# A two-layer decoder on one core: another order of the parts in the decoder group

## The edit

The same parts stand in `SHORT_ORDER` in another sequence; nothing else is changed, and each part executes the same instructions.

```diff
--- before.py
+++ after.py
@@ -1377,21 +1377,21 @@
 
 
 SHORT_ORDER = (
-    "R.statA0 R.rstdA R.statA1 T.k1 T.v1 T.ctx2 R.normA T.s0 T.ctx3 R.xaT0 T.load3 T.e0 T.s1 R.xaT1 T.e1 T.keep T.pt0 "
-    "T.e2 R.change0 T.k2 T.e3 R.mix0 R.mix1 T.s2 R.mix2 T.ah0 T.pt1 R.scan_max0 R.kvr0 T.load2 R.scan_max1 T.pt2 T.s3 "
-    "T.e4 R.rec0 R.kvr1 R.kvr2 R.kvr3 R.kvr4 R.kvr5 T.pt3 T.e5 T.ah1 T.e6 T.ah2 R.rec1 T.av0 T.e7 R.rec2 T.k3 T.catT0 "
-    "T.s4 R.exp_decay R.soft_r R.scan_sum0 T.pt4 R.log_sum T.wo0 T.e8 R.scan_sum1 T.statD0 T.pt5 T.e9 T.s5 R.rec3 "
-    "R.rec4 R.rec5 T.ah3 R.rec6 R.rec7 T.rstdD0 R.rec8 R.rec9 R.rec10 T.pt6 T.normD0 T.s6 T.scale0 T.e10 T.pt7 R.rec11 "
-    "R.exp_quad T.e11 R.log_den T.ah4 T.ah5 T.xs0 R.scan_aa0 T.pt8 R.scan_aa1 T.av1 R.rec12 T.e12 R.rec13 T.v2 R.rec14 "
-    "R.rec15 R.exp_cost R.rec16 T.pt9 T.clip0 T.v3 R.rec17 T.quant0 T.pt10 R.wr0 R.wr1 T.xqT0 R.statB0 R.statB1 "
-    "T.catT1 R.ctx0 R.ctx1 R.rstdB T.lin0 R.normB T.statE0 T.wo1 T.statD1 T.e13 T.s7 T.pt11 R.change1 T.ah6 R.xbT0 "
-    "R.xbT1 T.rstdD1 R.remix0 T.e14 T.ah7 T.ah8 T.normD1 T.pt12 T.scale1 T.av2 T.pt13 T.xs1 T.clip1 T.rstdE0 T.normE0 "
-    "T.pt14 R.kc0 T.e15 R.kc1 T.quant1 R.kc2 R.remix1 R.kc3 T.xqT1 T.catT2 T.lin1 T.statE1 R.load1 T.store0 T.wo2 "
-    "T.ah9 T.statD2 T.normD2 T.scale2 T.rstdD2 T.xs2 R.kc4 R.kc5 T.ah10 T.clip2 T.pt15 T.ah11 T.rstdE1 T.normE1 "
-    "R.gate0 T.quant2 R.kc6 T.av3 T.xqT2 R.kc7 T.catT3 T.lin2 T.statE2 T.wo3 T.store1 T.rstdD3 R.gate1 T.statD3 "
-    "R.soft_gate T.normD3 T.scale3 R.vc0 T.xs3 R.statC0 T.rstdE2 R.exp_gate T.store2 T.clip3 T.quant3 R.vc1 T.normE2 "
-    "R.statC1 T.xqT3 R.k0 R.normC T.lin3 R.rstdC R.v0 T.statE3 R.x4T0 R.x4T1 R.load0 T.rstdE3 T.store3 R.q0 T.normE3 "
-    "R.q1"
+    "T.load2 R.statA0 R.statA1 T.k1 R.normA T.s0 R.rstdA T.ctx2 R.mix0 R.mix1 T.keep T.load3 T.s1 R.change0 R.xaT0 "
+    "R.mix2 R.xaT1 T.e0 T.e1 T.v1 R.scan_max0 T.k2 T.pt0 T.s2 R.scan_max1 R.kvr0 R.kvr1 R.kvr2 R.kvr3 T.e2 R.rec0 "
+    "R.kvr4 R.kvr5 T.ah0 T.e3 R.load1 R.rec1 R.rec2 T.pt1 T.pt2 T.s3 T.ah1 R.exp_decay R.scan_sum0 T.pt3 R.scan_sum1 "
+    "T.e4 T.ah2 T.ctx3 T.av0 R.rec3 R.log_sum T.pt4 T.catT0 R.rec4 R.rec5 R.load0 T.wo0 T.e5 R.rec6 T.e6 R.rec7 "
+    "T.rstdD0 T.statD0 T.v2 R.rec8 T.normD0 R.soft_r R.rec9 R.rec10 T.s4 T.k3 T.scale0 R.rec11 R.scan_aa0 R.scan_aa1 "
+    "T.e7 R.rec12 R.exp_quad T.pt5 T.xs0 T.pt6 T.ah3 R.rec13 T.s5 R.rec14 T.clip0 T.e8 R.rec15 T.e9 R.log_den T.pt7 "
+    "R.rec16 T.quant0 T.ah4 R.rec17 T.pt8 T.ah5 T.e10 T.e11 T.av1 T.v3 R.exp_cost T.s6 T.xqT0 T.pt9 R.wr0 R.wr1 "
+    "R.statB0 T.catT1 R.statB1 T.e12 T.lin0 R.normB T.e13 T.statE0 R.rstdB T.wo1 T.statD1 T.pt10 T.ah6 T.s7 R.remix0 "
+    "R.xbT0 R.xbT1 T.rstdD1 R.change1 T.ah7 R.ctx0 T.ah8 T.normD1 T.pt11 T.scale1 T.xs1 T.pt12 T.pt13 T.e14 T.clip1 "
+    "T.e15 T.av2 R.kc0 T.quant1 R.remix1 R.kc1 R.kc2 R.kc3 T.normE0 T.rstdE0 T.xqT1 R.kc4 T.catT2 T.rstdD2 T.lin1 "
+    "T.statE1 T.wo2 T.pt14 T.statD2 T.normD2 T.ah9 R.gate0 T.rstdE1 T.ah10 T.store0 T.ah11 T.pt15 T.scale2 T.xs2 "
+    "T.clip2 T.normE1 R.kc5 R.kc6 T.quant2 T.av3 T.xqT2 R.kc7 T.catT3 T.lin2 T.statE2 T.store1 R.gate1 T.wo3 T.statD3 "
+    "R.soft_gate T.rstdE2 T.rstdD3 T.normD3 T.scale3 R.vc0 T.xs3 R.statC0 T.clip3 T.normE2 T.quant3 R.vc1 R.statC1 "
+    "R.k0 R.exp_gate R.ctx1 R.rstdC R.normC T.xqT3 T.store2 R.v0 T.lin3 T.statE3 R.x4T0 R.x4T1 T.rstdE3 T.store3 R.q0 "
+    "R.q1 T.normE3"
 ).split()
```

## The program it belongs to

```python
x = _layernorm(x + _L0_attn_ref(x, ...)); x = _layernorm(x + _L0_xattn_ref(x, ctx_1024, ...))
x = _layernorm(x + _L0_ffn_ref(x, ...))                       # 64 experts
x = _layernorm(x + _L1_attn_ref(x, ...))                      # "R" below
x = _layernorm(x + _L1_xattn_ref(x, ctx_1024, ctx_1024, mask_B_ik0, ...))   # "T" below
x = _layernorm(x + _L1_ffn_ref(x, ...))                       # "T" below

# _L1_attn_ref
xa = _ln(x, ln1_g, ln1_b); xp = _shift(xa)
k, v, r = mixes of xa and xp @ Wk, Wv, Wr
wkv = _wkv(w, u, k, v)                    # a scan over the 112 tokens
x1 = x + jax.nn.sigmoid(r) * wkv
xb = _ln(x1, ln2_g, ln2_b); xpb = _shift(xb)
kc = jnp.square(jax.nn.relu(xck @ Wck.T)) # 1024 wide
out = x1 + jax.nn.sigmoid(xcr @ Wcr.T) * (kc @ Wcv)
# _L1_xattn_ref: 16 heads of 16 channels; keys beyond valid_lens (69 here) are masked
out = softmax(q @ k.T / 4) @ v @ Wo
# _L1_ffn_ref
out = mxfp4_pseudo_quant(x) @ mxfp4_pseudo_quant(weight).T + bias
```

## Where the time went without the edit

| What | Value |
|---|---|
| time, median of three | 3029.09 us |
| the profiled execution's own time | 3046.51 us |
| its span | 3044.8 us |
| instructions | 48894 |
| PE busy in the span | 2579.8 us (85%) |
| DVE busy | 1750.5 us (57%) |
| ACT busy | 1257.2 us (41%) |
| POOL busy | 390.3 us (13%) |
| granted clock, mean | 0.91 |

### Profiler output for the unedited kernel

The page is one execution under the profiler, slowest core; times in us unless marked ns, Lnnn a source line. Parts: engine busy times, 40 slices in busy tenths (PEclk is TensorE's granted clock), DMA queues, the critical chain, the costliest instruction groups (busy, mean ns, idle before and its releaser), DMA issues. The chain is left out here.

```text
span 3044.8 us, 48894 instructions
## 1 busy us (share of the span) xinstructions
PE 2579.8 (85%) x14958; PEld 2093.9 (69%) x14958; DVE 1750.5 (57%) x3790; ACT 1257.2 (41%) x2905; POOL 390.3 (13%) x278
## 2 busy tenths in 40 slices
PE   6888898859999999999999997347878778787786
PEld 4566666558888888888888885235656556565565
DVE  1222223245666666666666664547686776867765
ACT  2332332234444444444444441426455464554543
POOL 0000000121111111111111110021211212212120
PEclk9999999879999999999999998577989889898797
DMA  5222222002222222222222223300000000000000
GB/s 147 66 65 65 65 65 59 29 25 79 78 78 78 78 78 78 78 78 78 78 78 78 78 76 83 92 0 14 20 2 18 4 15 19 2 18 6 14 10 8
DMA packets 170892, 157.98 MB, mean 52 GB/s; under 512 B 32899, under 2 KB 164493, under 8 KB 170797
## 3 DMA queue, kind: packets, MB, share of 16 engines
q1 hardware_dynamic: 166700, 153.29, 19.2%
q10 hardware_dynamic: 4096, 3.67, 0.4%
HBM read 82.44 MB, written 7.34 MB: 29 GB/s over the span
## 5 line engine op out<-in xcount | busy, mean ns | idle before, releaser
L903 PE MATMUL experts_bank<-experts_w,experts_slotsT 128*128 128x256 f32 x2048 | 479.3, 379 | 0.9 <-DMA experts_bias<-in_L_ffn_b 0.8
L903 PEld LDWEIGHTS experts_bank<-experts_w,experts_slotsT 128*128 128x128 f32 x2048 | 382.4, 190 | 52.7 <-DMA experts_bias<-in_L_ffn_b 1.2
L1049 DVE SCALAR_TENSOR_TENSOR mixed<-mixed,experts_rescale,experts_bank 112x257 f32<-112x257 f32 x512 | 234.4, 475 | 233.5 <-PE experts_bank L913 233.2
L913 PE MATMUL experts_bank<-experts_y,experts_combineT 128*112 128x257 f32 x1024 | 286.7, 386 | 4.2 <-DMA experts_y<-experts_y_mixed 3.4
L872 PE MATMUL experts_bank<-experts_phi,x2T 128*112 128x128 f32 x2048 | 252.9, 279 | 37.1 <-DMA experts_phi<-in_L_ffn_phi 36.4
L872 PEld LDWEIGHTS experts_bank<-experts_phi,x2T 128*112 128x112 f32 x2048 | 243.3, 182 | 45.6 <-issue 39.5
L883 PE MATMUL experts_bank<-experts_dispatch,X 112*128 112x128 f32 x2048 | 259.9, 278 | 3.9 <-POOL experts_dispatch L1064 3.9
L883 PEld LDWEIGHTS experts_bank<-experts_dispatch,X 112*128 112x128 f32 x2048 | 254.8, 194 | 11.5 <-POOL experts_dispatch L1064 4.2
L1064 POOL TENSOR_TENSOR experts_dispatch<-experts_dispatch,experts_factors 112x1024 f32<-112x1024 f32 x48 | 112.1, 2364 | 1028.1 <-DVE experts_factors L1021 1028.1
L1038 DVE TENSOR_TENSOR experts_y_mixed<-experts_bank,experts_bias 128x512 f32<-128x512 f32 x256 | 176.2, 688 | 112.9 <-PE experts_bank L903 99.8
L927 ACT ACTIVATE experts_slotsT<-experts_bank 128x512 f32<-128x512 f32 x256 | 152.9, 597 | 172.4 <-PE experts_bank L883 172.4
(11 more groups left out here) (312 smaller groups left out, 4433.5 us busy)
## 6 DMA issues: line engine op xcount, KB each, us to landing
experts_y<-experts_y_mixed SPq DMA_DIRECT2D x1024, 64.0 KB, 2.0
experts_w<-in_L_ffn_W SPq DMA_DIRECT2D x16, 1024.0 KB, 5.6
attn_key_scale<-in_x SPq DMA_DIRECT2D x32, 448.0 KB, 9.2
attn_ctx_rows<-in_ctx SPq DMA_DIRECT2D x8, 1500.0 KB
experts_bias<-in_L_ffn_b SPq DMA_DIRECT2D x16, 512.0 KB, 6.4
attn_bias<-in_fside_BxSxS SPq DMA_DIRECT2D x8, 656.2 KB, 19.5
short_ctx_rows<-in_ctx SPq DMA_DIRECT2D x32, 128.0 KB, 2.4
attn_x_in<-in_x SPq DMA_DIRECT2D x8, 448.0 KB, 11.0
```

The source lines that it names most:

```text
L903: last = nc.tensor.matmul(bank[:, i * D:(i + 1) * D], slotsT[:, k, (2 * pair + i) % HELD, n, :], w[:, n, k, :], start=(k == 0), stop=(k == ...
L913: nc.tensor.matmul(outs.banks[j % 2][0:S, 0:D + 1], combineT[:, j, :], y[:, Y_HOME[j // 8], j % 8, :], start=True, stop=True).then_inc(out ...
L1049: nc.vector.scalar_tensor_tensor(sums, sums, rescale[:, j:j + 1], outs.banks[j % 2][0:S, 0:D + 1], ALU.mult, ALU.add).then_inc(outs.moved, 1)
```

## Measured

The kernel now needs 0.64% less time.

The kernel after took 3010.94 us (median of five, 3009.49 to 3017.67) beside 3030.67 us for the kernel before (median of five, 3029.01 to 3036.19): a ratio of 0.9936, with a 95% interval of 0.9920 to 0.9952, so it is faster by 0.64%.

What follows compares the result with a forecast made beforehand. It took a turn as a stretch bound by DVE and ACT, then a longer one bound by PE. Seven turns at 2.5 us less give 17.5 us, first and last level: 3029 - 17 = 3012 us, range 2986 to 3040 us.

Steps and rivals of the forecast that it cites:

- 2.5 us off each of seven turns: Turns of both layers: of PE's 9.4 us wait about 2.5 us come off each, 7 x 2.5 = 17.5 us.
- PE waiting 9.4 us a turn: PE's largest wait, for ACT's move of a transposed group, while ACT stands 4.2 us before `exp_quad` and 5.9 before `log_den`.
- The second reason of the prediction: `ah0`, `pt1`, `pt2`, `s3` and `ctx3` are left for PE until the recurrence has begun, where it idled; no separate size.
- ACT's wait at `log_den`: In the recurrence, two groups and two moves ahead instead of one group: the 5.9 us wait falls by 3 to 4 us.
- The wait at `exp_quad`: In the recurrence's functions, ACT stands 4.2 us a turn for `rec10` ahead of `exp_quad`; no gain was counted.
- ACT's new wait for `statD0`: `rstdD0` makes ACT wait for `statD0`, which stands among the recurrence's steps; a loss without its own size.
- the reduction of `s3` on DVE: `s3` goes onto DVE inside the stretch that DVE bounds; a loss without its own size.
- `xqT0` in PE's way: PE must pass `xqT0` before `pt9` and `wr0`; a loss without its own size.
- the prediction's rival: Added DVE work delays `rec17` by more than PE gains: 2 us more in seven turns, 3043 us; slower by over 0.2%: 0.24.
- TensorE's clock: While DVE works through the recurrence, PE's granted clock was read as 0.71 and 0.50; the sum has no term for it.
- less to do in the stretch that it bounds: With PE work moved beside the recurrence, PE has less in the longer stretch of a turn that it bounds; no size.
- the last one about level: The last turn (T alone), like the first (R alone, its order kept), stays about level.

## Afterwards

### Why the prediction came out as it did

The prediction was 3012 us, from 2.5 us off each of seven turns and nothing elsewhere; measured were 3010.94 us, and 2.3 us off each of six turns between marks of the trace. The total was right, and several of its terms were not. That 2.5 and 2.3 lie so close is partly luck: no term of the sum stands for either of the two amounts, 6.1 and 3.7 us, of which the 2.3 us are the difference.

**The main cause.** The kernel is faster since the parts in the stretch of the recurrence (the steps on DVE from `rec0` to `rec17`, with their functions on ACT) stand in another interleaving, so that PE does more work beside the recurrence, 172 matmuls of the 600 of a turn instead of 141, and waits less for ACT and DVE: its idle time fell by 6.1 us a turn, and 3.7 us of it came back in matmuls that ran at a lower granted clock. It was shown by building the list up in steps. With the new sequence only as far as the start of the recurrence a turn took 126.4 us, as before, and the kernel 0.9983 of the time before; with the recurrence's stretch added it took 123.8 us and 0.9929; with all of the new list 124.1 us and 0.9936. The six turns of this list make up 14.0 us.

**Which wait.** The prediction named ACT, blocked at the exponential and the logarithm of the recurrence (`exp_quad`, `log_den`), as what kept PE waiting 9.4 us a turn. That holds in the new list: with `log_den` directly behind `exp_quad` there, ACT waited 6.8 us instead of 3.9 and the turn grew from 124.1 to 129.0 us. But the price came by a path that the prediction does not have: the blocked ACT was late with `exp_cost` too, DVE waited 4.2 us for it, and the recurrence itself took 40.1 us instead of 35.8. Nor is the place of `log_den` enough by itself: with it alone moved later in the old list, PE's wait was cut into 2.7, 5.9 and 1.1 us, and the turn grew from 126.4 to 129.1 us. The second reason of the prediction was PE work left for the time of the recurrence. The work did move there. By itself it brought nothing: with the new sequence only as far as the start of the recurrence, PE had 177 matmuls beside it and was still idle for 13.7 us, and a turn took 126.4 us. With `ctx3`, `ah0`, `pt1` and `pt2` ahead of the recurrence in the new list a turn took 129.0 us, but that also made the recurrence start 3.6 us later, so it does not give the worth of their place. The gain belongs to the arrangement; how much of it is due to which part stays open. What went as described is where it happened and which way; the mechanism was broader than the prediction had it.

**A mis-sized term.** ACT's wait at `log_den` was to fall by 3 to 4 us; it fell by 2.0 (5.9 to 3.9). The wait at `exp_quad`, 4.2 us, which was named but not counted as a gain, left the turns entirely; ACT's new wait of 4.1 us for `statD0` stands ahead of that place.

**The step that failed: what is given back.** Of PE's 9.4 us the prediction kept 2.5, and gave as reasons ACT's new wait for `statD0`, the reduction of `s3` on DVE, and `xqT0` in PE's way. The first exists (4.1 us in the turn looked at), but ACT's waits for these moments are 7.1 us a turn before and 7.4 after. The second came as a delay: the recurrence takes 35.8 us for 33.9, though how much of that is `s3` was not measured. That is the delay of about 2 us with which the prediction's rival had the kernel end slower, at 3043 us; it did not, as PE gained more in the rest of the turn. The last did not come: PE's wait for the quantised rows fell from 3.1 to 2.1 us. The real giver-back was TensorE's clock, which the prediction had read from its rows and then left out of the sum: 3.7 of the 6.1 us. PE worked at half clock for 28.3 us a turn instead of 21.8. The clearest case is the old list with only `log_den` moved: PE's queue unchanged, 0.7 us a turn less idle time, and yet the matmuls took 3.4 us more at 0.84 for 0.87. The Trainium skill says on its page "TensorE: Matmul & The Clock Gate" (section "HAM oscillation — how this bites in real kernels") that idle gaps between groups of matmuls bring the clock back to the lower level. The trace of before does not show the gap of 9.4 us as the cause. The clock had fallen 9 us ahead of it and stayed low through 9.0 us in which PE did not stop. Ahead of the fall PE was busy for 3.45 of 6.7 us, with no gap longer than 2.6 us:

```profile
2474.80:2481.50 6.70, 3.45 (x40) 2.83 (x40) 6.48 (x10) 6.05 (x16) 2.78 (x1) 1.00 0.00 0
2481.60:2490.60 9.00, 9.00 (x48) 7.88 (x46) 8.76 (x12) 3.94 (x7) 0.00 (x0) 0.50 0.00 1
```

(Columns: us, busy time and instructions of PE, PEld, DVE, ACT and POOL, granted clock, DMA share, GB/s.) After, with no gap longer than 3.2 us, 13 us of a turn in which PE was busy for 8.3 us were at 0.50 too. So taking the long gap away did not bring the full clock back.

**Where the time appears.** Cut at the starts of POOL's `change`, the stretch with the recurrence takes 61.1 us for 59.9 (means of six turns). The time appears behind it, where PE is nearly full: 46.6 us for 49.0, with 2.9 us idle for 6.0; and ahead of it: 16.4 us for 17.6. The prediction had said in one clause that PE would have less to do in the stretch that it bounds. That is right if one counts from the end of the recurrence to its next start (433 matmuls for 462), though not for the part behind the second `change` alone, which has 219 for 208.

**The end.** The part from the last input load to the end holds the seventh of the turns and the last one, T alone. The prediction had 2.5 us off the seventh and the last one about level. The part took 219.7 us in the quicker of two traces of before, and 211.6 us after, 8.2 us less. All of that is idle time of PE (55.5 and 47.0 us): its matmuls took 164.3 and 164.5 us, so here the clock is not the cause, although it was at 0.50 and 0.72 in the two traces of before, and at 1.00 after, in 24 us of the last turn. Why PE waits less in the last turn was not tested. By the traces the forecast missed 5.7 us here, against a loop that gave 14.0 us in six turns where 15 were expected and a first turn 1.3 us longer. That would be 20.9 us off in place of 17.5. The measured medians differ by 19.7 us, and the kernel before alone spread over 7 us beside the kernel after, so the agreement of the totals is closer than the terms justify.

**A reading.** The 125.7 us that the prediction read as a turn is a mean over seven unlike intervals between starts of `rec0`: 115.1 us for the first, 131.6 for the last, and 126.1 to 128.2 for the five between. The sum does not use it.

### What to carry to other kernels

Where engines work from lists in a fixed order, look for the function that makes one engine wait with other engines' work queued behind it, and give it as much independent work ahead as its input needs; but do not judge such a move alone, since each of three single moves around such a place made a turn longer by more than the whole arrangement shortens it. When an edit is meant to test one wait, read also when the bounding chain starts and how long it takes: two of the three moves delayed the recurrence itself, by 4.3 and by 3.6 us. Put a price on TensorE's clock before counting removed idle time as time saved: here 61% of it came back. And read the gain at the next stretch that TensorE bounds, not at the one that was rearranged.

### What the hardware showed unexpectedly

The granted clock is at one of two levels, shown as 0.50 and 1.00 in windows; the Trainium skill names them on "TensorE: Matmul & The Clock Gate" (section "What's actually happening") as 1.2 and 2.4 GHz. The same group of sixteen matmuls (L1690) took 1.13 us at 1.00 and 2.05 us at 0.50. Counting time at half clock as half, PE's work is 91.3 to 92.2 us a turn in each of the seven kernels (an estimate from the clock's records), while its busy time goes from 102.3 to 109.2 us: they differ in PE's busy time almost only by how much of it falls at half clock. The same stretch behind `change1` took 46.0 us in four turns of the kernel after, at 1.00 throughout, and 47.6 us in the other two, at 0.96, with the same instructions.

The lengths of turns gather at few values. Three lists with different waits (idle time of PE 22.0, 23.3 and 19.8 us a turn: the new list with `log_den` directly behind `exp_quad`, the old list with `log_den` behind `rec13`, the new list with four PE parts ahead of the recurrence) had turns of 129.6 to 130.0 us from the second on; four of the six of before took 126.2 to 126.3 us, and those of after 124.1 to 125.1 us from the second on. Why was not tested. It suggests that a change of a few tenths of a microsecond in a turn may be worth nothing or a whole step, so the equal prices of these three lists say little about the size of what each of them undid.
